# A two-layer graph network: five more tiles of the normalisation on VectorE, smaller last stores, and a new order of TensorE's first work

## The diff under test

Five more tiles (18, 23, 28, 33, 43) are normalised on VectorE and not on ScalarE, one tile in almost every iteration from 1 to 16. The last group of five tiles is loaded and stored as one of three and one of two. The comparisons that test the bounds of the slots are done in 12 instructions in place of 24. TensorE sums chunk 0 before it turns the own rows of chunks 0 and 1, and waits for the first layer's weights only behind that; the first half of these weights is loaded ahead of the store of the node scales. The near counts are prepared behind the last one-hot matrix of chunk 0.

```diff
--- before.py
+++ after.py
@@ -42,11 +42,11 @@
     TA = 112
     ACT_ROWS = 48
 
-    XG = (0, 2) + tuple(range(5, NT + 1, 5))
+    XG = (0, 2) + tuple(range(5, NT, 5)) + (NT - 2, NT)
     NG = len(XG) - 1
-    DVE_TILES = (4, 9, 14, 19, 24, 29, 34, 39, 44, 49)
-
-    DVE_AT = (2, 4, 7, 9, 11, 14, 16, 18, 21, 23)
+    DVE_TILES = (4, 9, 14, 18, 19, 23, 24, 28, 29, 33, 34, 39, 43, 44, 49)
+
+    DVE_AT = (1, 2, 4, 5, 6, 7, 8, 9, 10, 11, 12, 13, 14, 15, 16)
 
     TURN_AT = 18
 
@@ -378,14 +378,12 @@
             with nc.allow_non_contiguous_dma(reason="the factor in each row of the table"):
                 for n0, n1 in ((ACT_ROWS, TA), (TA, TR)):
                     sp.dma_start(table_rows[n0:n1, :, D:RW], factors[n0:n1, :, :]).then_inc(s_factor_out, 16)
+            sp.dma_start(weights[0][0], W10.rearrange("(k p) n -> p k n", p=P)).then_inc(s_w[0], 16)
             sp.wait_ge(s_scales, 1)
             sp.dma_start(node_scales.rearrange("(p t) c -> p (t c)", t=NT),
                          scal_all[:, :, :].rearrange("p t c -> p (t c)")).then_inc(s_scal_out, 16)
-            for k, w in enumerate((W10, W11)):
-                if k:
-
-                    sp.wait_ge(s_group, 1)
-                sp.dma_start(weights[0][k], w.rearrange("(k p) n -> p k n", p=P)).then_inc(s_w[0], 16)
+            sp.wait_ge(s_group, 1)
+            sp.dma_start(weights[0][1], W11.rearrange("(k p) n -> p k n", p=P)).then_inc(s_w[0], 16)
 
             def first_node(i):
                 return sp.value_load(base_i[0:1, bass.ds(i, 1)], min_val=0, max_val=BASE_MAX)
@@ -809,11 +807,14 @@
                 chunk_begin = begin[:, 0:K].rearrange("p (g j) -> p g j", j=4)
                 for n, (c, after_it, strip) in enumerate(BOUNDS):
                     broken = flags[:, 3 * K + 1 + n * K:3 * K + 1 + (n + 1) * K].rearrange("p (g j) -> p g j", j=4)
-                    for j in range(4):
-                        at = c + (SHORT + (j - 1) * SLOTS if j else 0)
-                        setup.add(nc.vector.scalar_tensor_tensor(
-                            out=broken[:, :, j], in0=chunk_begin[:, :, j], scalar=float(strip * Q),
-                            in1=slot_edge[:, :, at], op0=ALU.add, op1=ALU.is_gt if after_it else ALU.is_le))
+                    edge = slot_edge[:, :, SHORT:].rearrange("p g (j c) -> p g j c", c=SLOTS)[:, :, :, c]
+                    test = ALU.is_gt if after_it else ALU.is_le
+                    setup.add(nc.vector.scalar_tensor_tensor(
+                        out=broken[:, :, 0], in0=chunk_begin[:, :, 0], scalar=float(strip * Q),
+                        in1=slot_edge[:, :, c], op0=ALU.add, op1=test))
+                    setup.add(nc.vector.scalar_tensor_tensor(
+                        out=broken[:, :, 1:4], in0=chunk_begin[:, :, 1:4], scalar=float(strip * Q),
+                        in1=edge, op0=ALU.add, op1=test))
                 dve.wait_ge(s_violsum, 1)
                 setup.add(nc.vector.tensor_copy(flags[:, 3 * K:3 * K + 1], misc_ps[0:1, 128:129]))
                 setup.add(nc.vector.tensor_tensor(fixed, fixed, clipped, ALU.subtract))
@@ -1167,7 +1168,7 @@
                         one_hot(0, i, c)
                         if c == 0 and 1 <= i <= NC - 2:
                             hot_next(0, i - 1)
-                        if i == 0 and c == 5:
+                        if i == 0 and c == SHORT - 1:
                             count_first()
                         if i == 2 and c == 2:
                             count_second()
@@ -1422,11 +1423,15 @@
                 if L == 0:
 
                     pe.wait_ge(s_fac, 1)
+                    sums(0, 0)
                 transpose_own(L, 0)
                 transpose_own(L, 1)
+                pe.wait_ge(s_w[L], 32)
                 dense_own(L, 0)
                 for i in range(NC):
-                    if i < NC - 1:
+                    if L == 0 and i == 0:
+                        pass
+                    elif i < NC - 1:
                         sums(L, i)
                     else:
                         sums_last(L)
@@ -1443,9 +1448,7 @@
                 general(0)
                 general(1)
             with pe.If(bad < 1):
-                pe.wait_ge(s_w[0], 32)
                 layer(0)
-                pe.wait_ge(s_w[1], 32)
                 layer(1)
```

## What the kernel has to compute

```python
h = jnp.maximum(_layernorm(x, axis=-1), 0.0)
deg = segment_sum(ones, src);  dinv = where(deg > 0, rsqrt(deg), 0)
norm = -dinv[src] * dinv[dst]
def cheb_conv(h, W0, W1, b):
    tx1 = segment_sum(h[src] * norm[:, None], dst, num_segments=6250)
    return h @ W0 + tx1 @ W1 + b
g = cheb_conv(h, W1_0, W1_1, b1)
g = _layer_norm(g, gamma, beta)
g = where(g >= 0, g, 0.01 * g)
out = x + cheb_conv(g, W2_0, W2_1, b2)
```

## The kernel as it stood

| | |
|---|---|
| time, median of 3 runs | 2083.98 us (2083.77 to 2084.26) |
| the profiled execution: its time, its span | 2083.35 us, 2081.5 us |
| busy: TensorE, VectorE, ScalarE, GpSimd | 1742.9, 774.1, 316.4, 1506.8 us |
| the chain that ended last: GpSimd L557, issue, TensorE | 61%, 21%, 10% |
| gathers at L557 | 1536, 946 ns each; 472.5 us idle before them, of that 468.0 "issue" |
| 80 to 100 us: busy TensorE, VectorE, ScalarE, GpSimd | 10.07, 17.85, 14.18, 2.67 us |

### Profiler output for the unedited kernel

How to read it: one execution, slowest core, us unless ns; L and a number is a source line. 1 busy time by engine, 2 the same in 40 slices (tenths; PEclk the granted TensorE clock), 3 DMA queues, 4 the chain that set the end, 5 groups by cost and what they waited for, 6 DMA issues and landing times.

```text
span 2081.5 us, 25826 instructions
## 1 busy us (share of the span) xinstructions
PE 1742.9 (84%) x8692; PEld 669.5 (32%) x8692; DVE 774.1 (37%) x2405; ACT 316.4 (15%) x647; POOL 1506.8 (72%) x1596
## 2 busy tenths in 40 slices
PE   3559888888888888888888888888988888988888
PEld 3433333333223333323333333332332333333333
DVE  9844444444444444444442222221222222222211
ACT  7801111111111111111111011100111000110000
POOL 2277777777777777777777777777777777777774
PEclk9999999999999999999999999999999999999999
DMA  9898888888888888888878888888888888888885
GB/s 252 275 324 257 243 241 242 242 241 242 236 237 242 241 242 242 237 236 241 242 227 260 249 253 256 255 251 252 252 254 255 251 256 253 249 257 254 252 249 157
DMA packets 188683, 514.94 MB, mean 247 GB/s; under 512 B 45240, under 2 KB 46927, under 8 KB 187308
## 3 DMA queue, kind: packets, MB, share of 16 engines
q0 software_dynamic: 128576, 422.78, 69.2%
q1 hardware_dynamic: 56374, 90.16, 12.5%
q10 hardware_dynamic: 3608, 0.42, 0.3%
HBM read 472.40 MB, written 40.84 MB: 247 GB/s over the span
## 4 chain that ended last, share of the span: by engine, by line
POOL 61%; issue 21%; PE 10%; DVE 5%; DMA 1%; ACT 0%; SPq 0%; DVEq 0%; ACTq 0%
POOL arena L557 61%; PE ps L1222 4%; PE ps L1346 2%; DVE w_all L834 2%; PE ps L1385 1%; DVE work L834 1%; PE ps L1214 1%; DMA scal<-node_scales 1%; DMA arena<-table,idx_all 0%; DVE ps L1091 0%; ACT arena L684 0%; DVE stats L1094 0%; PE ps L1372 0%; DVE ps L1101 0%; PE ps L1261 0%
## 5 line engine op out<-in xcount | busy, mean ns | idle before, releaser
L557 POOL DMA_INDIRECT arena<-table,idx_all x1536 | 1453.7, 946 | 472.5 <-issue 468.0
L1346 PE MATMUL ps<-arena,hots 128*32 128x512 f32 x4940 | 707.4, 610 | 148.9 <-DVE hots L1013 79.2
L1346 PEld LDWEIGHTS ps<-arena,hots 128*32 128x32 f32 x4940 | 179.5, 110 | 651.1 <-issue 457.6
L1013 DVE TENSOR_SCALAR hots<-iota_f,loc_all,arena 128x64 f32<-128x64 f32 (+2 forms) x768 | 232.9, 331 | 346.2 <-DMA arena<-table,idx_all 344.6
L1222 PE MATMUL ps<-arena 128*128 128x512 f32 (+1 forms) x432 | 196.5, 597 | 35.8 <-ACT arena L684 35.8
L1222 PE MATMUL ps<-w_all,arena 128*128 128x512 f32 (+1 forms) x432 | 196.1, 597 | 35.8 <-ACT arena L684 35.8
L674 ACT ACTIVATE arena<-ps,scal 128x512 f32<-128x512 f32 x106 | 72.9, 688 | 929.3 <-PE ps L1372 888.3
L1222 PE MATMUL ps<-arena,work 128*128 128x512 f32 (+1 forms) x432 | 195.6, 595 | 0.0
L1222 PE MATMUL ps<-w_all,work 128*128 128x512 f32 (+1 forms) x432 | 192.2, 588 | 0.0
L1130 DVE SCALAR_TENSOR_TENSOR ps<-ps,scal,arena 128x512 f32<-128x512 f32 x52 | 39.5, 759 | 346.3 <-PE ps L1222 346.3
L1022 DVE TENSOR_SCALAR hots_next<-iota_f,loc_next 128x32 f32<-128x32 f32 x51 | 13.6, 267 | 395.7 <-PE ps L1372 395.7
(11 more groups left out here) (159 smaller groups left out, 766.2 us busy)
## 6 DMA issues: line engine op xcount, KB each, us to landing
arena<-table SPq DMA_DIRECT2D x106, 256.0 KB, 4.0
arena<-table,idx_all POOLq DMA_INDIRECT x1550, 3.9
table<-arena SPq DMA_DIRECT2D x53, 256.0 KB, 4.1
arena<-in_x_dram SPq DMA_DIRECT2D x53, 256.0 KB, 4.9
out_dram<-arena SPq DMA_DIRECT2D x53, 256.0 KB
table<-arena SPq DMA_DIRECT2D x10, 1124.4 KB
arena<-in_x_dram POOLq DMA_DIRECT2D x9, 1120.0 KB, 35.3
w_all<-in_L_gnn_W_dram SPq DMA_DIRECT2D x2, 1024.0 KB, 12.0
```

Of the source, the lines that this page charges most:

```text
L557: nc.gpsimd.indirect_dma_start(out=rows_of(n, c)[0:rn, 0:RW if L == 0 else D], out_offset=None, in_=table[L][0:NEAR if near else N, :], in ...
L1013: hot = nc.vector.tensor_scalar(hot_of(n, c)[:, cols], iota_f[:, cols], loc, factor_of(i, c), ALU.is_equal, ALU.mult)
L1346: return nc.tensor.matmul(tx_ps[n % 2][strip, :], hot_of(n, c)[:, strip], rows_of(n, c)[:, 0:D], start=start, stop=stop)
```

## Forecast, written ahead of the run

The prediction took GpSimd's gathers to bound the kernel from about 100 us on. Its terms, 5.6 + 5.9 - 1.0 - 1.1 = 9.4 us later, gave 2093.5 us, range 2088.5 to 2097.5.

## Measured

New time over old: 1.0056, so slower.

The changed kernel took 2092.55 us (median of 5 runs, 2091.84 to 2099.36) against 2083.98 us for the kernel before (now also 5 runs, 2080.26 to 2084.26). The ratio estimated from all these runs is 1.0056, 95% interval 1.0045 to 1.0066, so the changed kernel is slower. The quotient of the two medians alone is smaller, 1.0041 (8.57 us); the estimate of 1.0056 stands for 11.7 us, as two of the five runs after took 2096.12 and 2099.36 us. The profiled execution is one of the shorter ones; it took 2092.21 us, with a span of 2090.4 us against 2081.5.

What follows compares the result with a forecast made beforehand.

Steps and rivals of the forecast that it cites:

- GpSimd bounds, and the end moves with its first gather behind the flag: From about 100 us on GpSimd issues one gather every 1.25 us; the end moves with that run's start at 119.17 us.
- A tile costs VectorE 1.1 us, five cost 5.6: In VectorE's histogram loop each tile taken from ScalarE adds 1.1 us, so the five more tiles add 5.6 us.
- The tiles come too early in the loop, and VectorE stalls: In VectorE's loop, iteration 7 wants tile 23 at 34.6 us, its rows land at 40.6; VectorE stalls 5.9 us in all.
- The merged comparisons return 1.0 us: Twelve fewer comparisons of slot bounds return about 1.0 us, as 24 took 2.32 us.
- 1.1 us of slack between the flag and GpSimd: The flag came at about 117.0 us, the gathers of chunk 0 ended at 118.14, so VectorE has some 1.1 us to spare.
- The table is ready 4 to 8 us earlier, and that is off the path: Ahead of the gathers of chunk 0: the table is ready perhaps 4 to 8 us earlier, but GpSimd then waits for the flag.
- TensorE's order and the early weights bring nothing at the end: Near 140 us they save TensorE some microseconds, where GpSimd doesn't wait for it: nothing at the end.

## Looking back

### Why the prediction was right, and where its terms were off

The prediction said 2093.5 us, 0.45% slower; the kernel took 2092.55 us against 2083.98, 0.41% more by the medians and 0.56% (0.45 to 0.66) as estimated from all runs. The main cause is the one it named: the five more tiles on VectorE, and the early iterations at which VectorE takes up its tiles, end VectorE's loop 10.0 us later (106.91 us for 96.89), with the loop comes the flag (126.29 for 117.01), and with the flag the start of the 1536 gathers that GpSimd issues without a pause to the end (128.45 for 119.17). The gathers before that, those of chunk 0, don't depend on the flag. With the old tiles and all the rest of the change the kernel took 1.0009 times the time before (1.0000 to 1.0019); with the new tiles and nothing else 1.0055 (1.0040 to 1.0071). What the traces account for is the 8.9 us between the two profiled spans; runs of one kernel differ by 4 to 8 us among themselves, and that scatter, which the prediction had no term for, isn't explained.

- **GpSimd bounds, and the end moves with its first gather behind the flag.** Right. The gather came 9.28 us later and the span grew by 8.9 us; 946 ns and 0.3 us of pause per gather didn't change.
- **A tile costs VectorE 1.1 us, five cost 5.6.** Right. With the same 15 tiles taken up only behind the landing of their rows, the loop ended at 102.44 us, 5.55 later than before.
- **The tiles come too early in the loop, and VectorE stalls.** Right in kind; 5.9 us were forecast (its own figures, 40.6 less 34.6, make 6.0), 4.6 measured, in four waits of 0.36 to 1.79 us. The forecast took the moment at which ScalarE had got its data (40.6 us) as the landing of the group with tile 23; VectorE had it at 39.45 in the changed kernel. But the stall differs between executions, 2.7 to 7.5 us in four profiled ones with this schedule, and 5.9 lies among them, so that 4.6 is one draw. With the same tiles taken up behind the landing of their rows VectorE didn't stall, and the kernel took 1.0032 times the time before (1.0020 to 1.0045) and not 1.0056. It could have been less: the stored row factors had not landed when the flag came, and held the gather to 125.55 us, 3.2 us more than the flag asked for.
- **The merged comparisons return 1.0 us.** They returned 0.85: each of the 6 on three columns of chunks takes somewhat longer than one of the 24 did.
- **1.1 us of slack between the flag and GpSimd.** Wrong. There was none: GpSimd starts its next gather 2.16 us behind the flag, in the kernel before (117.01 to 119.17), in the changed one, with the tiles alone, and with VectorE's steps behind the flag put in another order (one run). The gathers of chunk 0 ended at 118.14 in the kernel before, and the 1.03 us behind them were taken as GpSimd's own time for the branch, when they were the rest of the 2.16. With the old tiles and the rest of the change the flag came at 115.80, and the gather at once behind those of chunk 0, at 118.10. This error and that of the stall had opposite signs: 5.6 + 5.9 - 1.0 - 1.1 = 9.4 was forecast, 5.6 + 4.6 - 0.85 - 0.0 = 9.35 is what the measured terms make, and 9.28 was measured. That the two sums meet to 0.1 us is luck.
- **The table is ready 4 to 8 us earlier, and that is off the path.** Off the path is right, and for one more reason than was said; the size was too high. Where nothing else held GpSimd, the first gather of chunk 0 was released by the table at 97.68 to 99.80 us in three kernels with the new tiles, for 100.09 before: 0.3 to 2.4 us earlier. In the changed kernel the DMA engines were idle from 98 us on, yet GpSimd began its gathers of chunk 0 at 107.33, later than the 100.09 of before, since a cast of 14 partitions held it for 18.6 us, until VectorE's loop was over. With this cast moved to ScalarE the first gather itself was held for 12.5 us instead, and the kernel took 1.0060 times the time before (1.0046 to 1.0074).
- **TensorE's order and the early weights bring nothing at the end.** Right within 0.2%: with the old tiles and these kept, the kernel took 1.0009 times the time before. GpSimd waited for TensorE for 0.3 us in the whole kernel before, and not at all in the changed one, so it has little to gain there. TensorE's lower clock in the changed kernel, 0.50 of full from 100 to 140 us, didn't lengthen the rest: from the first gather behind the flag to the end it took 1961.95 us, for 1962.33 before.

That VectorE's loop holds GpSimd was seen in two kinds of GpSimd instructions, a cast and a gather. In the changed kernel it cost nothing at the end: even so the gathers of chunk 0 were done at 124.6 us, and the flag came at 126.29. In the kernel before, the cast of 14 partitions began at 76.28 us and ended at 82.67, when VectorE had just begun the statistics of a tile (82.44), an instruction with one input in SBUF; the loop's own instructions have two. In the changed kernel the cast began at 88.54, when VectorE's last tile was already done (81.4), and ended at 107.17, just behind the start of the first instruction after the loop (106.91). With the old tiles and the rest of the change, the larger cast just ahead of it began at 75.79 us, right before a two-input instruction (75.89), and took 6.98 us, until the statistics of the same tile (82.00 to 82.67) were done; in the kernel before it was through when that instruction began, and took 0.83. The Trainium skill, page "SBUF — State Buffer", section "Who interferes with whom", says that a VectorE instruction with two inputs in SBUF contends with a GpSimd instruction that reads SBUF. The traces agree: each held cast ended during an instruction of VectorE with one input or within 0.3 us of it, and each held gather 1.0 us behind VectorE's loop. That early tiles take such openings out of the end of the loop is argued from the casts of 14 partitions (6.39 us before, 3.99 with the tiles taken up later, 18.63 in the changed kernel), and wasn't tried by itself. The cast and the next gather of the kernel before, and the statistics at which the cast ended:

```profile
76.28 6.39 POOL L503 CAST loc_all<-dst_rows 14x128 f32<-14x128 int32 x1
100.09 1.04 POOL L510 DMA_INDIRECT arena<-table,idx_all  x1 [17.43 <-DMA table<-arena]
```

```profile
82.44 0.68 DVE L843 BATCH_NORM_STATS2 stats<-arena 125x6 f32<-125x512 f32 x1
```

The larger cast with the old tiles and the rest of the change:

```profile
75.79 6.98 POOL L500 CAST loc_all<-dst_rows 128x768 f32<-128x768 int32 x1 [15.23 <-DVE iota_i L873]
```

### What to carry to other kernels

Before work is moved to an engine because another is busier, ask which of the two releases the engine that sets the end: in the kernel before ScalarE was busy with the tiles and its copies to 93.7 us and VectorE with its loop to 96.9, but only VectorE's last product started the long run of gathers, and the 9.3 us put in front of it showed at the end. Work at a fixed place of an in-order engine's loop also needs its data landed by then; taking the tiles up behind the landing gave back 0.24 of the 0.56 points (0.11 by the medians), until the landing of the factors came last. And an idle time right before the critical instruction isn't slack until a run in which its last condition comes earlier has shown whether it shrinks.

### What was unexpected of the hardware

- GpSimd took 2.16 us from VectorE's flag in SBUF to its next gather, in which it reads the flag and takes a branch, the same to 0.01 us in the four kernels in which the flag came last.
- A GpSimd instruction that meets VectorE's unbroken run of two-input instructions can be held to the end of the run: 18.63 us for a cast of 14 partitions by 128, where one of the same shape earlier in the kernel took 0.47 to 2.31 us; 12.51 us for a gather that otherwise takes 0.95, when the casts were ScalarE's.
- The factors of the rows, 6250 pieces of 8 bytes, landed 20.2 to 21.5 us behind their issue in the three kernels in which their landing released the gathers, in two of these with 1 MB of weights behind them in the same queue and in one without. With the tiles taken up later the DMA share was 1.03 to 1.88 from 108 to 118 us while only 14 to 116 GB/s moved. The Trainium skill, page "DMA: Bandwidth & Descriptors", section "Specifications", gives 512 B as the smallest transfer at line rate; the low rate at a full share, with pieces of 8 bytes in flight, agrees with it.
